# Attention of the second layer: scores and context products for two key tiles in a row, four exponential buffers, and the last group's output taken tile by tile

## The chip, the cores and the metric

The kernel runs on the eight cores of one Trainium2 chip. A core has a TensorE (PE, with its weight loads PEld), a VectorE (DVE), a ScalarE (ACT), a GpSimd (POOL), a SyncE that issues DMAs (SP), and PSUM, a memory of 8 banks of 512 f32 columns into which TensorE writes. Each of the four sequences of 1024 tokens is shared by two cores; both cores of a pair hold all 1024 tokens as keys and compute 512 of them as queries, every second tile of 128. The time is that of the slowest core, in microseconds (us). The change is judged on the median of several runs.

## The reference

Two layers, each `x = x + attention(layernorm(x)) + ffn(layernorm(x))`, on `x` of 4 x 1024 x 256. The feed-forward part of layer 0 is a soft tree of depth 8, that of layer 1 a mixture of 8 experts (top 2) with a shared one. The change touches only the attention of layer 1 and the output product behind it:

```python
kqv = x @ W_kqv + b_kqv                                # 16 heads of 16
scores = jnp.einsum('bhtd,bhsd->bhts', Q, K)           # causal
attn = jax.nn.softmax(scores / jnp.sqrt(dk), axis=-1)
out = jnp.einsum('bhts,bhsd->bhtd', attn, V)
return out @ W_o + b_o                                 # added to x, then stored
```

## The kernel before, in words

Every engine walks one list of events, `ORDER`, and does its own part of each event; nothing overtakes within an engine, and engines wait for each other on counting semaphores. The last part of the list is written by `attention_order`.

The 16 heads are four groups `g` of four. A group works over the 8 key tiles `n`; key tile `n` is seen by the query tiles from `n // 2` on, so the width of its scores is 512, 512, 384, 384, 256, 256, 128, 128 query columns. For one key tile:

- `S0` and `S1` are the scores of heads 0 and 1, and of heads 2 and 3, laid out as keys x queries. They stand in PSUM banks 0 and 1 (`S0`) and 2 and 3 (`S1`). On even tiles each head gets a second, masking matmul. TensorE may write `S0` of a tile only when ScalarE has done the exponential of `S0` of the tile before (`p_ready`), and `S1` likewise: there is one place for each half.
- ScalarE turns each half into exponentials with one ACTIVATE of two heads, into `PT[n % 2]`.
- `PV` is the context product: four heads, each with 32 columns of the array and 32 partitions of its own in bank 5 (`CTX_BANK`), f32. It needs both exponentials of its tile.
- `CE` copies the summed context out (ACT), `CT` turns it with four transposes, DVE divides by the row sums.

The scores of a key tile are written into the list one tile ahead: step `t` holds `S0` and `S1` of tile `t + 1`, and `PV` of tile `t`.

Meanwhile the row maxima of the *next* group are found, by `find_max`: 24 events `A` (a score product of queries x keys of up to 512 columns, in a ring of the three banks 4, 6, 7, read by a DVE maximum each), two events `N` (DVE alone: it gathers the maxima of two heads and splits them into three bf16 parts, five small instructions), and four events `NT` (four matmuls of TensorE that turn the maxima, and an ACT copy into the rows of `QS`). The group's own `S` needs these rows. Events of `find_max` are dealt out over the steps by `LOAD` and spread between the events of a step; they are used up in tile 5 of group 2. Group 3 has none beside it.

At the end the context of the four groups is multiplied by `W_o` in two halves of 128 rows. `O1` turns a half (4 transposes, ACT copies the f32r high part), `O2` takes the low part (DVE), `O3` is the product of one half, three matmuls of 256 columns for each of the 4 query tiles, and `O4` adds it to `xs` (DVE). The first half, of groups 0 and 1, goes in between the tiles of group 3, in banks 6 and 7; the second needs group 3, and stands at the very end, followed by the stores (`SP`).

## Time and profile before

| | |
|---|---|
| median of 3 runs | 373.43 us (372.63 to 373.92) |
| profiled execution | 372.84 us |
| its span, slowest core (core 1) | 371.1 us |
| spans of the eight cores | 366.6 to 371.1 us |
| PE / DVE / ACT / POOL busy | 80 / 60 / 46 / 32% of the span |
| chain that ended last | PE 53%, DVE 14%, DMA 13%, issue 7%, ACT 6% |

The span is the time from the first to the last instruction of a core; the profiled execution took 1.7 us more than its slowest core's span. Busy shares are averages over very different stages, and the change lies in the last 90 us alone. A start in a view of the timeline is in us from the core's first instruction; the end of a matmul is modelled, so what a matmul costs TensorE is read from one start to the next. Between brackets stands how long the engine was idle and what ended it.

### The profile page before, as it was taken

How to read it: one execution, taken by the hardware profiler on the slowest of the kernel's cores; microseconds unless marked ns; L12 is line 12 of the kernel's file. 1: busy time of each engine (PE TensorE's matmuls, PEld its weight loads, DVE VectorE, ACT ScalarE, POOL GpSimd, SP SyncE). 2: the span in 40 equal slices, each digit the busy share in tenths (PEclk: the TensorE clock that was granted, in tenths of full speed). 3: DMA queues.
4: the chain of work that ended last, by engine and by line, in shares of the span. 5: the costliest groups of instructions: out<-in, count | busy, mean ns of one | idle time of the engine just before them, and what ended most of it. 6: DMA issues, size and time to landing. Idle time of an engine off the chain costs nothing.

```text
span 371.1 us, 6132 instructions; the slowest of 8 cores (366.6 to 371.1 us)
## 1 busy us (share of the span) xinstructions
PE 295.4 (80%) x2228; PEld 223.8 (60%) x2228; DVE 223.3 (60%) x466; ACT 171.3 (46%) x322; POOL 117.0 (32%) x207
## 2 busy tenths in 40 slices
PE   1271591978498387999999999999988989898984
PEld 0260591977497287777887888966654444444353
DVE  4381381886367473375478598579675768776023
ACT  3151075365284423054464366334134657566760
POOL 4055044023807372246266653434450000000000
PEclk9997597798589776699999999999999999999996
DMA  8489868868846977105253336990005900000001
GB/s 163 97 199 179 167 102 202 172 154 146 182 72 107 223 167 135 43 4 132 71 139 115 114 95 184 193 283 31 0 0 97 174 7 4 0 2 0 2 2 57
DMA packets 81408, 39.09 MB, mean 105 GB/s; under 512 B 58037, under 2 KB 76090, under 8 KB 80994
## 3 DMA queue, kind: packets, MB, share of 16 engines
q1 hardware_dynamic: 78850, 34.99, 44.0%
q10 hardware_dynamic: 2304, 3.67, 3.5%
q8 instruction: 18, 0.29, 0.3%
q0 software_dynamic: 224, 0.03, 0.2%
q14 instruction: 12, 0.10, 0.1%
HBM read 29.32 MB, written 9.22 MB: 104 GB/s over the span
## 4 chain that ended last, share of the span: by engine, by line
PE 53%; DVE 14%; DMA 13%; issue 7%; ACT 6%; SPq 5%; POOL 1%; ACTq 1%; POOLq 0%
PE PS L1113 27%; DMA scr_qk<-piece 6%; PE PS L1312 5%; PE PS L1275 4%; PE PS L1299 4%; DMA piece<-scr_qk 4%; PE PS L1171 3%; DVE nmp L902 3%; DVE piece L732 2%; PE PS L1190 2%; SPq L524 2%; ACT piece L958 2%; DMA piece<-in_b_o 1%; PE PS L1284 1%; PE PS L1191 1%
## 5 line engine op out<-in xcount | busy, mean ns | idle before, releaser
L1113 PE MATMUL PS<-xb,piece 128*128 128x512 f32 (+1 forms) x336 | 81.8, 391 | 8.4 <-DVE xb L732 8.1
L1113 PEld LDWEIGHTS PS<-xb,piece 128*128 128x128 f32 x336 | 59.7, 208 | 18.6 <-DVE xb L732 8.5
L902 DVE TENSOR_REDUCE nmp<-PS 128x1 f32<-128x512 f32 (+1 forms) x96 | 53.4, 595 | 26.2 <-PE PS L1278 23.8
L1093 ACT ACTIVATE piece<-PS 128x1024 f32<-128x1024 f32 (+3 forms) x64 | 42.3, 705 | 18.2 <-PE PS L1302 10.4
L1113 PE MATMUL PS<-piece,piece 128*128 128x512 f32 (+1 forms) x216 | 46.5, 361 | 0.0
L831 DVE TENSOR_REDUCE nm<-PS 128x4 f32<-128x512 f32 x32 | 20.0, 683 | 38.0 <-PE PS L1171 38.0
L1171 PE MATMUL PS<-piece,piece 104*128 104x128 bf16 x128 | 16.8, 297 | 30.7 <-DMA piece<-scr_qk 22.9
L719 POOL TENSOR_TENSOR piece<-piece,piece 128x512 fp32r<-128x512 f32 x20 | 30.1, 1505 | 32.9 <-ACT piece L1059 32.9
L1113 PEld LDWEIGHTS PS<-piece,piece 128*128 128x128 f32 x216 | 35.7, 201 | 4.7
L1171 PEld LDWEIGHTS PS<-piece,piece 104*128 104x128 bf16 x128 | 14.1, 122 | 32.3 <-issue 20.2
L1275 PE MATMUL PS<-piece,piece 103*128 103x512 bf16 (+1 forms) x96 | 31.0, 349 | 1.8 <-DVE nmp L902 1.5
L1299 PE MATMUL PS<-piece,piece 103*128 103x512 bf16 (+3 forms) x128 | 29.0, 300 | 1.7 <-ACT piece L1065 0.9
L1003 ACT ACTIVATE piece<-PS 128x512 f32<-128x512 f32 x32 | 19.0, 599 | 23.2 <-PE PS L1191 22.2
L715 POOL TENSOR_TENSOR piece<-piece,piece 128x512 f32<-128x512 f32 x16 | 21.2, 1326 | 23.7 <-DVE piece L877 23.7
L1190 PE MATMUL PS<-piece,piece 104*128 104x128 bf16 x128 | 25.1, 289 | 2.2 <-ACT piece L997 2.2
L732 DVE TENSOR_TENSOR piece<-piece,piece 128x128 fp32r<-128x128 f32 (+3 forms) x26 | 20.4, 810 | 9.7 <-ACT piece L1032 9.5
L1312 PE MATMUL PS<-piece,piece 128*32 128x512 f32 (+3 forms) x256 | 24.7, 444 | 0.3 <-ACT piece L1093 0.3
L1191 PE MATMUL PS<-piece,pick 128*128 128x128 bf16 x128 | 24.7, 258 | 0.0
L1275 PEld LDWEIGHTS PS<-piece,piece 103*128 103x128 bf16 x96 | 9.3, 97 | 23.0 <-DVE nmp L902 13.4
L1054 ACT ACTIVATE piece<-PS 128x512 f32<-128x512 f32 x20 | 11.9, 597 | 24.0 <-PE PS L1113 21.9
L646 POOL TENSOR_TENSOR rstd<-var,half 128x1 f32<-128x1 f32 (+2 forms) x11 | 7.1, 644 | 49.8 <-DVE var L742 49.7
L1190 PEld LDWEIGHTS PS<-piece,piece 104*128 104x128 bf16 x128 | 15.6, 122 | 3.8 <-issue 3.8
(150 smaller groups left out, 525.1 us busy)
## 6 DMA issues: line engine op xcount, KB each, us to landing
scr_qk<-piece SPq DMA_DIRECT2D x8, 384.0 KB, 6.8
piece<-scr_qk SPq DMA_DIRECT2D x16, 192.0 KB, 3.8
piece<-in_w_gate SPq DMA_DIRECT2D x10, 256.0 KB, 3.2
piece<-in_w_up SPq DMA_DIRECT2D x10, 256.0 KB, 4.0
piece<-in_w_down SPq DMA_DIRECT2D x10, 256.0 KB, 4.5
piece<-scr_qk SPq DMA_DIRECT2D x16, 128.0 KB, 3.9
piece<-scr_v SPq DMA_DIRECT2D x8, 256.0 KB, 3.6
piece<-scr_cmb ACTq DMA_DIRECT2D x8, 256.0 KB, 3.3
```

The costliest lines, as they stand in the source:

```text
L715: G.tensor_tensor(h, h, cb[r % 2], ALU.mult).then_inc(s["hf_ready"], 1)
L719: G.tensor_tensor(HR[n % NHR][:, 1, :], HS[n % NHS], HR[n % NHR][:, 0, :].bitcast(F32), ALU.subtract).then_inc(s["hlow_ready"], 1)
L732: return V.tensor_tensor(to, whole, high.bitcast(F32), ALU.subtract)
L902: V.tensor_reduce(nmp[:, hh, i, part:part + 1], PS[:, BANK[event], 0:a_width(i, part)], AX.X, ALU.max).then_inc(s["a_maxed"], 1)
L1093: A.activation(PT[n % 2][:, 2 * p:2 * p + 2, 0:w], PS[:, 2 * p:2 * p + 2, 0:w], ACT.Exp, scale=SCALE).then_inc(s["p_ready"], 1)
L1113: last = M.matmul(to, left(a, k), right(z, k), start=start and n == 0, stop=stop and n + 1 == len(passes))
L1171: last = M.matmul(PS[:, BANK[event], c * P:(c + 1) * P], quad_columns(QS0, ROWS_0, n, c), quad_columns(KS0, ROWS_0, n, c), start=True, sto ...
L1190: M.matmul(to, quad_columns(KS0, ROWS_0, n, c), quad_columns(QS0, ROWS_0, n, c), start=True, stop=False)
L1191: last = M.matmul(to, pick[:, Q4 * c + b:Q4 * c + b + 1].to_broadcast([P, P]), nrT[j % 2], start=False, stop=True)
L1275: last = M.matmul(PS[:, BANK[event], 0:w], QS[g][0:ROWS_1, hh, i * P:(i + 1) * P], KS[g][0:ROWS_1, hh, part * C:part * C + w], start=True, ...
L1299: last = M.matmul(PS[:, hh, 0:C - q0], KS[g][0:ROWS_1, hh, n * P:(n + 1) * P], QS[g][0:ROWS_1, hh, q0:C], start=True, stop=not own)
L1312: last = M.matmul(PS[32 * hh:32 * hh + 32, CTX_BANK, q0:C], vaug[:, n, g * G4 + hh, :], PT[n % 2][:, hh, 0:C - q0], start=n == 0, stop=n = ...
```

## The change

The list is written by pairs of tiles. An even step `t` now holds the scores of tiles `t + 2` and `t + 3`, an odd step the context products of tiles `t - 1` and `t`. `PT` has four buffers, and the exponential of a tile waits for the context product four tiles earlier. The wait of `S0` and `S1` for the exponential of the tile before, the three banks of `A`, and the shares of `find_max` in each step stay.

In group 3 the context product goes to two banks: columns of query tiles 0 to 2 (`CUT` = 384) to bank 5, those of query tile 3 to bank 6. No key tile after 5 reaches query tiles 0 to 2, so their context is taken out after tile 5 (`CEq`, `CTq`, `O1q`, each with index 0), and that of query tile 3 after tile 7 (index 1). The output product is no longer cut in halves: `O3q` does, for one query tile, the bias and both halves, 7 matmuls of 256 columns, all four of them at the end, each in a bank of its own, with one addition and one store for each.

```diff
@@ -206,7 +205,15 @@
 LEAD = 8
-OUTPUT = [[("O1", 0, 0), ("O2", 0, 0)], [], [("O3", 0, 0)], [("O4", 0, n) for n in range(OWN)]]
+LASTG = NG - 1
+PTS = 4
+
+
+BATCH = (range(0, OWN - 1), range(OWN - 1, OWN))
+CUT = BATCH[1][0] * P
+OUTPUT = {2: [("O1", 0, 0)], 5: [("CEq", 0, 0)], 6: [("CTq", 0, 0)], 7: [("O1q", 0, 0)]}
+AFTER = [("CEq", 0, 1), ("O3q", 0, 0), ("CTq", 0, 1), ("O3q", 0, 1), ("O1q", 0, 1), ("O3q", 0, 2), ("O3q", 0, 3)]
+CTXQ_BANK, TURN_BANK, CROSS_BANK, OUT_BANKS = (5, 6), (7, 3), (4, 4), (0, 1, 2, 7)
 LOAD = (45, 45, 36, 36, 25, 25, 15, 15)
...
@@ -214,25 +221,26 @@
     steps = [(g, t) for g in range(NG) for t in range(TB)]
     maxima = [e for g in range(1, NG) for e in find_max(g)]
     per_group, at = len(maxima) // (NG - 1), LEAD
-    order, end = [("S0", 0, 0), ("S1", 0, 0)] + [("YT", 0, j) for j in range(OWN)], []
+    scores = lambda k: [(e, *steps[k]) for e in ("S0", "S1")] if k < len(steps) else []
+    order, end = scores(0) + scores(1) + [("YT", 0, j) for j in range(OWN)], []
     for k, (g, t) in enumerate(steps):
         upto = min(len(maxima), LEAD + per_group * g + per_group * sum(LOAD[:t + 1]) // sum(LOAD))
         found, at = maxima[at:upto], max(at, upto)
-        cut = [len(found) * m // 4 for m in range(5)]
-        main = [(e, *steps[k + 1]) for e in ("S0", "S1") if k + 1 < len(steps)] + [("PV", g, t)]
+        main = scores(k + 2) + scores(k + 3) if t % 2 == 0 else [("PV", g, t - 1), ("PV", g, t)]
         to = order if g < NG - 1 else end
-        for m in range(4):
-            to += found[cut[m]:cut[m + 1]] + main[m:m + 1]
+        for m in range(len(main)):
+            to += found[len(found) * m // len(main):len(found) * (m + 1) // len(main)] + main[m:m + 1]
+        if not main:
+            to += found
         if t == 1 and g > 0:
             to.append(("CT", g - 1, 0))
-        if t == TB - 1:
+        if t == TB - 1 and g < LASTG:
             to.append(("CE", g, 0))
-        if g == NG - 1 and 2 <= t < 2 + len(OUTPUT):
-            to += OUTPUT[t - 2]
-    end += [("CT", NG - 1, 0), ("O1", 0, 1), ("O2", 0, 1), ("O3", 0, 1)] + [("O4", 0, OWN + n) for n in range(OWN)]
-    return order, end
+        if g == LASTG:
+            to += OUTPUT.get(t, [])
+    return order, end + AFTER
 def orders():
...
@@ -417,7 +425,7 @@
         free[0] = experts_at
         KS += [take([G4, T], BF16) for _ in range(2)]
         QS += [take([G4, C], BF16) for _ in range(2)]
-        PT = [take([G4, C]) for _ in range(2)]
+        PT = [take([G4, C]) for _ in range(PTS)]
         ctxN = take([OWN, D])
         CA = take([C])
         cT = [take([2, C], F32R) for _ in range(KD)]
...
@@ -1087,19 +1101,28 @@
                     A.copy(QS[g][ROWS:ROWS + MAXR, n, :], PS[ROWS:ROWS + MAXR, BANK[event], :]).then_inc(s["nr_ready"], 1)
                 elif kind in ("S0", "S1"):
                     p, w = int(kind[1]), C - n // 2 * P
-                    if p == 0 and g * TB + n >= 2:
-                        act.wait_ge(s["pv_done"], g * TB + n - 1)
+                    if p == 0 and g * TB + n >= PTS:
+                        act.wait_ge(s["pv_done"], g * TB + n - PTS + 1)
                     act.wait_ge(s["s_scored"], 2 * (g * TB + n) + p + 1)
-                    A.activation(PT[n % 2][:, 2 * p:2 * p + 2, 0:w], PS[:, 2 * p:2 * p + 2, 0:w], ACT.Exp,
+                    A.activation(PT[n % PTS][:, 2 * p:2 * p + 2, 0:w], PS[:, 2 * p:2 * p + 2, 0:w], ACT.Exp,
                                  scale=SCALE).then_inc(s["p_ready"], 1)
                 elif kind == "CE":
                     act.wait_ge(s["pv_done"], (g + 1) * TB)
                     if g > 0:
                         act.wait_ge(s["ctxT_done"], g)
                     A.copy(CA, PS[:, CTX_BANK, :]).then_inc(s["c_evac"], 1)
+                elif kind == "CEq":
+
+                    act.wait_ge(s["pv_done"], LASTG * TB + 2 * BATCH[n][-1] + 2)
+                    if n == 0:
+                        act.wait_ge(s["ctxT_done"], LASTG)
+                    A.copy(CA[:, columns(n)], PS[:, CTXQ_BANK[n], columns(n)]).then_inc(s["c_evac"], 1)
                 elif kind == "O1":
-                    act.wait_ge(s["woT_done"], n + 1)
-                    A.copy(cT[n][:, 0, :], PS[:, BANK[event], :]).then_inc(s["wohigh_ready"], 1)
+                    act.wait_ge(s["woT_done"], 1)
+                    A.copy(cT[0][:, 0, :], PS[:, BANK[event], :]).then_inc(s["wohigh_ready"], 1)
+                elif kind == "O1q":
+                    act.wait_ge(s["woT_done"], n + 2)
+                    A.copy(cT[1][:, 0, columns(n)], PS[:, CROSS_BANK[n], columns(n)]).then_inc(s["wohigh_ready"], 1)
         @block.tensor
...
@@ -1308,31 +1331,46 @@
                         pe.wait_ge(s["v_evac"], TB)
                         if g > 0:
                             pe.wait_ge(s["c_evac"], g)
-                    for hh in range(G4):
-                        last = M.matmul(PS[32 * hh:32 * hh + 32, CTX_BANK, q0:C], vaug[:, n, g * G4 + hh, :],
-                                        PT[n % 2][:, hh, 0:C - q0], start=n == 0, stop=n == TB - 1)
+                    pieces_ = [(CTX_BANK, q0, C, TB)]
+                    if g == LASTG:
+
+                        pieces_ = [(CTXQ_BANK[0], q0, CUT, TB - 2)] * (q0 < CUT) + [(CTXQ_BANK[1], CUT, C, TB)]
+                    for bank, q_from, q_to, steps in pieces_:
+                        for hh in range(G4):
+                            last = M.matmul(PS[32 * hh:32 * hh + 32, bank, q_from:q_to], vaug[:, n, g * G4 + hh, :],
+                                            PT[n % PTS][:, hh, q_from - q0:q_to - q0], start=n == 0, stop=n == steps - 1)
                     last.then_inc(s["pv_done"], 1)
                 elif kind == "CT":
                     pe.wait_ge(s["c_evac"], g + 1)
                     for j in range(OWN):
                         last = M.transpose(PS[:, BANK[event], j * P:(j + 1) * P], CA[:, j * P:(j + 1) * P], ident[:, :])
                     last.then_inc(s["ctxT_done"], 1)
+                elif kind == "CTq":
+                    pe.wait_ge(s["c_evac"], LASTG + n + 1)
+                    if n == 1:
+                        pe.wait_ge(s["p_ready"], 2 * NG * TB)
+                    for j in BATCH[n]:
+                        last = M.transpose(PS[:, TURN_BANK[n], j * P:(j + 1) * P], CA[:, j * P:(j + 1) * P], ident[:, :])
+                    last.then_inc(s["ctxT_done"], 1)
                 elif kind == "O1":
-                    pe.wait_ge(s["cn_done"], NG // KD * (n + 1))
+                    pe.wait_ge(s["cn_done"], NG // KD)
                     for j in range(OWN):
-                        last = M.transpose(PS[:, BANK[event], j * P:(j + 1) * P], ctxN[:, j, n * P:(n + 1) * P], ident[:, :])
+                        last = M.transpose(PS[:, BANK[event], j * P:(j + 1) * P], ctxN[:, j, 0:P], ident[:, :])
                     last.then_inc(s["woT_done"], 1)
-                elif kind == "O3":
+                elif kind == "O1q":
+                    pe.wait_ge(s["cn_done"], LASTG + n + 1)
                     pe.wait_ge(s["wolow_ready"], n + 1)
-                    if n > 0:
-                        pe.wait_ge(s["p_ready"], 2 * NG * TB)
-                    for j in range(OWN):
-                        if n == 0:
-                            bias(output(j, n), BO, D)
-                        three(output(j, n), lambda a, k: cT[k][:, a, j * P:(j + 1) * P], lambda z, k: wo_r[:, z, k, :], n > 0,
-                              blocks=[n]).then_inc(s["wo_done"], 1)
-            pe.wait_ge(s["wo_added"], KD * OWN)
+                    for j in BATCH[n]:
+                        last = M.transpose(PS[:, CROSS_BANK[n], j * P:(j + 1) * P], ctxN[:, j, P:2 * P], ident[:, :])
+                    last.then_inc(s["woT_done"], 1)
+                elif kind == "O3q":
+                    pe.wait_ge(s["wolow_ready"], 2 if n in BATCH[0] else 3)
+                    pe.wait_ge(s["p_ready"], 2 * NG * TB)
+                    bias(output(n), BO, D)
+                    three(output(n), lambda a, k: cT[k][:, a, n * P:(n + 1) * P], lambda z, k: wo_r[:, z, k, :],
+                          False).then_inc(s["wo_done"], 1)
+            pe.wait_ge(s["wo_added"], OWN)
 # ---- launch: eight cores; the host only lays out
```

What the list makes of TensorE is seen in three places. In the rows, `piece39_88`, `piece73_122` and `piece74_123` are keys and `piece41_90`, `piece75_124` and `piece76_125` queries; `piece42_91` is the values; `piece77_126` to `piece80_129` are the buffers of `PT`; `ident` and `identb` are unit matrices.

**Place 1: TensorE at the end of group 1, where the first tiles of group 2 are scored.** Before:

```order
L1299 MATMUL PS<-piece75_124,piece73_122 128x512
L1302 MATMUL PS<-mask_k,identb 128x128
L1299 MATMUL PS<-piece75_124,piece73_122 128x512
L1302 MATMUL PS<-mask_k,identb 128x128
L1312 MATMUL PS<-piece78_127,piece42_91 32x128 x4
L1275 MATMUL PS<-piece74_123,piece76_125 128x512
L1278 MATMUL PS<-mask_q,identb 128x128
L1275 MATMUL PS<-piece74_123,piece76_125 128x512
L1299 MATMUL PS<-piece75_124,piece73_122 128x512 x2
L1275 MATMUL PS<-piece74_123,piece76_125 128x256
L1278 MATMUL PS<-mask_q,identb 128x128
L1299 MATMUL PS<-piece75_124,piece73_122 128x512 x2
```

The same place in the changed kernel:

```order
L1322 MATMUL PS<-piece75_124,piece73_122 128x512
L1325 MATMUL PS<-mask_k,identb 128x128
L1298 MATMUL PS<-piece74_123,piece76_125 128x512
L1322 MATMUL PS<-piece75_124,piece73_122 128x512
L1325 MATMUL PS<-mask_k,identb 128x128
L1322 MATMUL PS<-piece75_124,piece73_122 128x512
L1325 MATMUL PS<-mask_k,identb 128x128
L1322 MATMUL PS<-piece75_124,piece73_122 128x512 x2
L1298 MATMUL PS<-piece74_123,piece76_125 128x512
L1301 MATMUL PS<-mask_q,identb 128x128
L1322 MATMUL PS<-piece75_124,piece73_122 128x512 x2
```

Before, the masked scores of `S1` (the first four rows) are followed by a context product and two `A`, and then come the unmasked `S0` and `S1` of the next tile. Now the unmasked `S0` of the next tile follows right behind the masked `S1`, with no context product between.

**Place 2: TensorE between two context products of group 2.** Before, the last rows ahead of the product of tile 1, and that product:

```order
L1299 MATMUL PS<-piece75_124,piece73_122 128x384
L1302 MATMUL PS<-mask_k,identb 128x128
L1299 MATMUL PS<-piece75_124,piece73_122 128x384
L1302 MATMUL PS<-mask_k,identb 128x128
L1284 MATMUL PS<-identb,ns 3x128 x4
L1312 MATMUL PS<-piece78_127,piece42_91 32x512 x4
```

In the changed kernel, from the product of tile 0 to that of tile 1:

```order
L1340 MATMUL PS<-piece77_126,piece42_91 32x512 x4
L1307 MATMUL PS<-identb,ns 3x128 x4
L1298 MATMUL PS<-piece74_123,piece76_125 128x256
L1301 MATMUL PS<-mask_q,identb 128x128
L1298 MATMUL PS<-piece74_123,piece76_125 128x512
L1340 MATMUL PS<-piece78_127,piece42_91 32x512 x4
```

The scores between the two products have moved away, and an `NT` and two `A` stand there.

**Place 3: TensorE in the last tiles of group 3.** Before, from the product of tile 5 on:

```order
L1312 MATMUL PS<-piece78_127,piece42_91 32x256 x4
L1299 MATMUL PS<-piece76_125,piece74_123 128x128 x4
L1312 MATMUL PS<-piece77_126,piece42_91 32x128 x4
L1312 MATMUL PS<-piece78_127,piece42_91 32x128 x4
L1318 MATMUL PS<-ident,piece80_129 128x128 x4
L1324 MATMUL PS<-ident,piece79_128 128x128 x4
L1113 MATMUL PS<-wo_r,piece82_131 128x256 x12
```

In the changed kernel, from the last scores on:

```order
L1322 MATMUL PS<-piece76_125,piece74_123 128x128 x4
L1340 MATMUL PS<-piece77_126,piece42_91 32x128 x8
L1340 MATMUL PS<-piece78_127,piece42_91 32x128 x8
L1353 MATMUL PS<-ident,piece82_131 128x128 x3
L1340 MATMUL PS<-piece79_128,piece42_91 32x128 x4
L1340 MATMUL PS<-piece80_129,piece42_91 32x128 x4
L1365 MATMUL PS<-ident,piece81_130 128x128 x3
L1140 MATMUL PS<-bias_r,ones_r 128x256
L1136 MATMUL PS<-wo_r,piece83_132 128x256 x3
L1136 MATMUL PS<-wo_r,piece84_133 128x256 x3
L1353 MATMUL PS<-ident,piece82_131 128x128
L1140 MATMUL PS<-bias_r,ones_r 128x256
```

The turn of query tiles 0 to 2 (L1353, three transposes) now stands ahead of the products of tiles 6 and 7, and 28 matmuls of 256 columns stand behind them where 12 stood.

## Rows read from the trace of the kernel before

**Rows 1.** Spans of the cores: the slowest, and its mean granted clock

```profile
core 1: 371.1 us, clock 0.907
```

**Rows 2.** Windows of core 1: busy time of each engine, clock, DMA

```profile
core 1: us, PE busy (x) PEld busy (x) DVE busy (x) ACT busy (x) POOL busy (x), PEclk, DMA share, GB/s
302.00:323.00 21.00, 18.77 (x180) 8.97 (x172) 15.63 (x38) 13.30 (x21) 0.00 (x0) 1.00 0.01 2
344.00:361.00 17.00, 15.94 (x154) 7.66 (x152) 2.88 (x7) 11.90 (x20) 0.00 (x0) 1.00 0.01 2
364.00:367.00 3.00, 1.60 (x8) 1.47 (x8) 1.11 (x2) 0.59 (x1) 0.00 (x0) 0.50 0.00 0
```

**Rows 3.** Groups by line and form, 281 to 361 us: TensorE in NT

```profile
L1284 PE MATMUL PS<-identb,ns 128*3 128x128 bf16 x48 | 4.6, 218 | 6.7 <-DVE ns L758 5.1 <-DVE nmp L902 1.6
```

**Rows 4.** Timeline of TensorE in group 1 (start, us, instructions, idle before)

```profile
305.62 0.38 PE L1275 MATMUL PS<-piece,piece 103*128 103x512 bf16 x1
305.84 0.59 PE L1299 MATMUL PS<-piece,piece 103*128 103x512 bf16 x2
306.27 0.27 PE L1275 MATMUL PS<-piece,piece 103*128 103x256 bf16 x1
...
306.87 0.38 PE L1275 MATMUL PS<-piece,piece 103*128 103x512 bf16 x1
307.18 1.06 PE L1312 MATMUL PS<-piece,piece 128*32 128x512 f32 x8
308.18 0.39 PE L1275 MATMUL PS<-piece,piece 103*128 103x512 bf16 x1
...
310.78 0.22 PE L1284 MATMUL PS<-identb,ns 128*3 128x128 bf16 x1 [0.53 <-DVE nmp L902]
...
319.99 0.38 PE L1284 MATMUL PS<-identb,ns 128*3 128x128 bf16 x4 [1.69 <-DVE ns L758]
```

**Rows 5.** Timeline of TensorE one group later

```profile
331.70 0.22 PE L1284 MATMUL PS<-identb,ns 128*3 128x128 bf16 x1 [0.53 <-DVE nmp L902]
```

**Rows 6.** Timeline of TensorE in layer 0: context products in a row

```profile
108.77 1.08 PE L1199 MATMUL PS<-piece,piece 128*32 128x128 f32 x32
```

**Rows 7.** Timeline of TensorE and ScalarE, start of group 3

```profile
344.51 0.38 PE L1299 MATMUL PS<-piece,piece 103*128 103x512 bf16 x1
...
345.06 0.38 PE L1299 MATMUL PS<-piece,piece 103*128 103x512 bf16 x1
...
345.32 1.94 ACT L1093 ACTIVATE piece<-PS 128x1024 f32<-128x1024 f32 x2 [0.68 <-PE PS L1302]
...
346.40 0.61 PE L1299 MATMUL PS<-piece,piece 103*128 103x512 bf16 x2 [0.27 <-ACT piece L1093]
...
347.31 0.60 PE L1299 MATMUL PS<-piece,piece 103*128 103x512 bf16 x2 [0.31 <-ACT piece L1093]
```

**Rows 8.** Timeline of VectorE in group 1: maxima around N

```profile
308.66 0.69 DVE L902 TENSOR_REDUCE nmp<-PS 128x1 f32<-128x512 f32 x1 [0.62 <-PE PS L1278]
...
310.31 1.61 DVE L902 TENSOR_REDUCE nmp<-PS 128x1 f32<-128x256 f32 x3
...
318.11 0.69 DVE L902 TENSOR_REDUCE nmp<-PS 128x1 f32<-128x512 f32 x1 [0.23 <-PE PS L1278]
```

**Rows 9.** Timeline of ScalarE in group 1: copy of NT

```profile
320.41 0.58 ACT L1087 CAST piece<-PS 3x512 bf16<-3x512 f32 x1 [1.42 <-PE PS L1284]
```

**Rows 10.** Timeline from the first output product to the last addition

```profile
356.42 0.38 PE L1117 MATMUL PS<-bias_r,ones_r 128*128 128x256 f32 x1
...
358.39 0.23 PE L1299 MATMUL PS<-piece,piece 103*128 103x128 bf16 x1
...
360.63 0.43 PE L1312 MATMUL PS<-piece,piece 128*32 128x128 f32 x8 [0.34 <-ACT piece L1093]
361.12 0.59 ACT L1099 COPY piece<-PS 128x512 f32<-128x512 f32 x1 [0.55 <-PE PS L1312]
...
365.53 2.93 PE L1113 MATMUL PS<-wo_r,piece 128*128 128x256 f32 x12 [1.40 <-DVE piece L732]
...
368.50 0.42 DVE L929 TENSOR_TENSOR xs<-PS,xs 128x256 f32<-128x256 f32 x1 [0.21 <-PE PS L1113]
```

More of the change, by code:

```diff
@@ L275 @@
 KEPT = {("G", 0, 0): [0], ("U", 0, 0): [1], ("G", 0, 1): [2], ("D", 0, 0): range(ACC, ACC + KD), ("PV", 0, 0): [CTX_BANK],
-        ("O3", 0, 0): [OUT_BANK, OUT_BANK + 1]}
+        ("PV", LASTG, 0): [CTXQ_BANK[1]], ("CTq", 0, 0): [TURN_BANK[0]]}
 def share_banks():
@@ L501, in build @@
         by_quarter = lambda k: cS[:, :, k, :].rearrange("p c (t b) -> p c t b", b=Q4)
-        output = lambda j, k: PS[:, OUT_BANK + j // 2, j % 2 * D:(j % 2 + 1) * D] if k == 0 else PS[:, j, 0:D]
+        output = lambda j: PS[:, OUT_BANKS[j], 0:D]
+        columns = lambda b: slice(BATCH[b][0] * P, (BATCH[b][-1] + 1) * P)
         in_quads = lambda a: a.rearrange("p (c t) -> p c t", c=Q4)
@@ L625, in _ @@
                             sp.dma_start(dst[ROWS:ROWS_1, :, :], src.unsqueeze(1).to_broadcast([MAXR + OWN, G4, w])).then_inc(stack[g_], 16)
-                elif kind == "O4" and n >= OWN:
+                elif kind == "O3q":
                     sp.wait_ge(s["wo_added"], n + 1)
-                    sp.dma_start(out.rearrange("(n p) d -> p n d", p=P)[:, n - OWN, :], xs[:, n - OWN, :]).then_inc(s["stored"], 16)
+                    sp.dma_start(out.rearrange("(n p) d -> p n d", p=P)[:, n, :], xs[:, n, :]).then_inc(s["stored"], 16)
             sp.wait_ge(s["stored"], OWN * 16)
```

31 lines of the change are left out of this document (18 added, 13 removed).

## The prediction

> **What bounds the kernel now.** I read the spans first. The slowest is core 1 with 371.1 us [rows 1], so its trace is the one that counts, and 372.84 us, the profiled execution's own time, is the base of the sum. Then the windows of the attention stage. In a stretch as long as one group, TensorE is busy 18.77 of 21 us, VectorE 15.63 and ScalarE 13.30; in group 3, which has no maxima beside it, it is TensorE 15.94 of 17 and ScalarE 11.90 [rows 2]. So TensorE bounds the stage, and the change is worth what it does to TensorE's order and to TensorE's waits. A group takes 20.92 us: its first wait comes at 310.78 and, one group later, at 331.70, each time 0.53 us [rows 4, 5]. The reader is to see that the waits are few and regular. In the three groups with maxima, TensorE idles 1.6 us in all for the maxima's DVE reads (3 x 0.53) and 5.1 us for the DVE chain ahead of `NT` (3 x 1.69) [rows 3, 4]: 2.22 us per group, and almost nothing for ScalarE. That is the cover which the old order gives: between `S0` of a tile and `S0` of the next there stand `S1`, a context product and some `A`.
>
> **What pairing removes.** A context product has a price beside its work. From an `A` of 512 columns to the product is 0.31 us where the same `A` ahead of scores takes 0.22 (305.62 to 305.84), and the product takes 1.00 us (307.18 to 308.18) [rows 4]. Sixteen such blocks of 128 columns in layer 0 show the work alone: 32 recorded matmuls of 128 columns take 1.08 us, 8 take 0.43, so four heads by 128 columns cost (1.08 - 0.43) / 3 = 0.22 us [rows 6, 10], four times that 0.87. So each product between full-width matmuls pays 0.09 going in and 0.13 coming out, 0.22 us, and two that really follow each other save that once. The Trainium skill (TensorEngine Tiling (Array Packing), Key Properties) states it as a rule: changing the tiling mode drains TensorE, using another tile of the same mode does not. By that rule, 32 products in 16 pairs would give back 16 x 0.22 = 3.5 us, and the trace's two prices agree with a drain. But the rows of place 2 decide how often it applies: between the two products of a pair stand an `NT` and two `A`, full-width matmuls. Only where the maxima are used up do two products touch: the last two pairs of group 2 and the four of group 3, 6 x 0.22 = 1.3 us. In the rest nothing is saved.
>
> **What pairing adds.** `S0` and `S1` still have one place each in PSUM, and `S0` of the second tile of a pair must wait for the exponential of the first. Group 3's start shows that loop bare: `S0` starts at 344.51, its exponential at 345.32, the next `S0`, which waited for it, at 346.40, the next `S1`, which waited for the second exponential, at 347.31: 1.89 and 2.80 us after the first `S0` [rows 7]. Masked scores of 512 columns take 0.55 us (344.51 to 345.06 [rows 7]), unmasked 0.43 (305.84 to 306.27 [rows 4]). I lay the new order over these, block by block, for a group with maxima:
> - Tiles 0 and 1 of the next group scored (place 1): `S0` 0.55, `A` 0.22, `S1` 0.55 = 1.32, so TensorE waits 0.57; then 0.43 and a masked `A` 0.28 bring it to 2.60, and it waits 0.20. Together 0.77, new.
> - Tiles 2 and 3, 384 columns, three `A` between: the same count gives about 0.3, new (an estimate: exponentials shorter by a quarter).
> - Products of tiles 0 and 1: the `N` in this block holds VectorE. Ahead of an `N` the last maximum starts at 308.66 and the next one behind it at 310.31, 1.65 later [rows 8]. In the new order three `A` stand ahead of the first product and two behind it, all in the same three banks; the two behind find their banks still unread. I get 0.08 + 0.45 + 0.39 = 0.9, where 0.53 was.
> - The second `N`: `NT` starts 1.88 us after the last maximum has started (318.11 to 319.99 [rows 4, 8]). Before, two short scores lay in between, wait 1.69. Now the product of tile 3 (0.87) and a score (0.23) do, but the last maximum starts half a microsecond later, since two `A` come together behind the product: 0.5 + 1.88 - 0.87 - 0.23 = 1.3. And behind `NT`, `S1` of tile 7 waits for an exponential that now stands behind ScalarE's copy of `NT`, 0.58 us [rows 9]: about 0.45, new, since no product lies between any more.
>
> The sum is 0.77 + 0.3 + 0.9 + 0.1 + 1.3 + 0.45 = 3.8 us (0.1 for tiles 4 and 5), against 2.22. Laid out from start to start, the same walk gives a period of 22.1 us against 20.92, that is 1.2; the two ways differ by small waits of before that no row names, and I take 1.4 per group. Three groups: 4.2. In group 0 the four `YT` no longer stand between tiles 0 and 1, which uncovers another 0.4. Less the one pair that touches, 0.2: **groups 0 to 2, +4.4 us** (bounds: +1.5 if only the 0.77 is real and the `NT` waits fall as computed; +6 if all of 1.6 is and more of the exponentials get late).
>
> **Group 3 and the end.** Before: from 344.51 to the end of the last addition, 368.50 + 0.42 = 368.92 [rows 7, 10], 24.4 us. Now, with no `A` for cover: scores 5.3, products of tiles 0 to 5 with their switches 4.5, the last pair of group 2 0.65, `CT` and `O1` 1.1, and waits for exponentials in each pair: 0.79 + 0.49, then 0.27 + 0.70 + 0.37 (behind the copy of `CE`), 0.55 + 0.27, 0.43 + 0.16, together 4.0. That makes 15.6 us to the end of the product of tile 5. Before, the attention part with the output products of the first half (356.42 to 358.39, 1.97 us [rows 10]) took 16.5 to the end of tile 7 (360.63 + 0.43). From there the chain through `CEq`, `CTq`, `O1q` to the first `O3q`: before, from the copy at 361.12 to the product at 365.53 it is 4.41 us [rows 10]; with three tiles instead of four in each step I take 3.9, copy start included. The products of tiles 6 and 7 lie beside it. Then 28 matmuls of 256 columns and two short turns. Their price hangs on the clock. The last 12 took 365.53 to 368.1, 0.21 each, at a granted clock of 0.50, the 1.2 GHz level [rows 2, 10]; 16 in the midst of group 3 took 1.97 us, 0.12 each, at the full level. So 3.7 or 6.4 us, then 0.83 for the last addition as before. Sum: 15.6 + 3.9 + 3.7 + 0.8 = 24.0 or 15.6 + 3.9 + 6.4 + 0.8 = 26.7. The clock fell before when TensorE had short work between long waits, and it will have the same around `CTq` and `O1q`, but then it has dense work again. I take 25.6, nearer the low level: **+1.2 us** (bounds -0.4 and +2.3). The early take-out of three query tiles is hidden beside tiles 6 and 7 for under 1 us only, since those tiles are narrow; moving the first half's product from the middle to the end costs it back. Four `PT` buffers cost nothing and free nothing: ScalarE never waited for them.
>
> Sum: 372.84 + 4.4 + 1.2 = 378.4 us. The median of the runs shown, 373.43, is 0.6 above the profiled execution; I forecast **378.6 us**.
>
> **The rivals.**
> - *The waits go where the cover grows (faster).* Place: the DVE chain ahead of `NT`. If it is covered by the product of tile 3 altogether (wait 1.69 to 0.5) and the second scores find their exponentials done, each group gains 0.5 to 1.5, touching pairs 1.3, and the end 0.4: about 370 us. If even the pairs with an `A` between paid one switch only, 3.5 us instead of 1.3, 368. For it: 5.1 us of waits do stand there [rows 3]. Against it: the loop of 1.89 us [rows 7] is longer than the 1.32 us of work put into it. It decides if that loop is under 1.3 us. Chance 0.15.
> - *The two sides cancel*, or TensorE's queue hides half of what I counted: 372.3 to 374.5 us. Chance 0.09.
> - *The clock falls inside group 3.* TensorE would be busy there about 12 of 16 us instead of 15.94 of 17 [rows 2]. At the lower level its scores and products, 10 us, take twice that, partly in the waits: 5 us more, 384 us. The granted clock held 1.00 through all of the stage so far, with waits of 1.69. Chance 0.08.
> - *As forecast, slower*: 375 to 382 us, chance 0.68.
>
> **How the numbers follow.** What a measurement here can tell from no change is about 0.3%, 1.1 us. Faster by more holds the first rival, 0.15, and a little of the second, 0.16; within it most of the second, 0.08; slower the rest, 0.76. The likeliest case has its own range of 375 to 382; reaching to the cancelling case and leaving out the first rival and the last, it is 372.6 to 382.0.
>
> **What the changed profile would show.** TensorE's scores waiting for ScalarE's exponential in groups 0 to 2, 0.5 to 0.6 us at the second `S0` of each group's first pair (0.8 in groups 0 and 3); a period of 22.1 us from `NT` to `NT`; the long `NT` wait near 1.3 instead of 1.69; two `A` after the first product waiting 0.4 us each for VectorE; in group 3 about 4 us of waits for exponentials; a last stretch of 28 matmuls that begins some 1.5 us after the product of tile 7 and starts at 1.2 GHz. I am wrong if the second `S0` of a pair does not wait, if `A` and products arrange themselves so that VectorE's chain is hidden, or if products with an `NT` or `A` between them pay no second switch.

## The result, and the profile after

The changed kernel takes 377.76 us (median of 6 runs, 375.94 to 378.19; one, at 395.81, was disturbed and is left out of the comparison), the kernel before 373.83 beside it. The ratio is **1.011**, with a 95% interval of 1.0074 to 1.0147: slower by 3.9 us, against 378.6 us and slower in the forecast. The profiled execution took 377.65 us; its slowest core is core 3.

The first view is the list of spans with the mean granted clock. The reader is to see that the slowest core is not the typical one: core 3 has the lower clock of the two.

```profile
core 2: 375.0 us, clock 0.932
core 3: 375.8 us, clock 0.923
```

I measured the same three lengths on every core in every run: from the first 512-column score of a group to that of the next, and from the start of group 3 to the end of the last addition (the end, for short). On core 2 the rows of TensorE are these, one for each group, and the last addition on VectorE:

```profile
282.89 0.38 PE L1322 MATMUL PS<-piece,piece 103*128 103x512 bf16 x1 [0.90 <-ACT piece L1079]
...
304.53 0.39 PE L1322 MATMUL PS<-piece,piece 103*128 103x512 bf16 x1
...
327.10 0.39 PE L1322 MATMUL PS<-piece,piece 103*128 103x512 bf16 x1
...
348.78 0.39 PE L1322 MATMUL PS<-piece,piece 103*128 103x512 bf16 x1
...
372.30 0.42 DVE L943 TENSOR_TENSOR xs<-PS,xs 128x256 f32<-128x256 f32 x1 [0.50 <-PE PS L1136]
```

Groups 0 to 2 take 21.64 + 22.57 + 21.68 = 65.89 us, the same within 0.02 on seven cores. Before, core 1 has 20.82 + 20.93 + 19.97 = 61.72. So **the groups cost +4.2 us**. The end takes 372.72 - 348.78 = 23.94 us on seven cores, where core 1 before has 24.41 [rows 7, 10]: **the end gives back 0.5** (0.35 against the 24.3 of most cores before). Together that is +3.7 to +3.8, near the +3.9 of the medians.

That is the price of the new order at the full clock, and core 1 is the only core before that kept it. The seven others took 63.2 us in groups 0 to 2, since their clock fell there once (last section); after the change seven cores kept the clock. From such a core before to such a core after, groups and end together grew by 89.8 - 87.5 = 2.3 us only. How much of the medians' 3.9 us goes by the one price and how much by the other, one profiled execution of each kernel doesn't settle, since the time is that of the core that ends last.

Where the groups' time went is in TensorE's waits, from the start of group 0 to that of group 3 (columns: line that waits, what it waits for, us in total, times, longest). Before, core 1:

```profile
PE PS L1284 <- DVE ns L758: 5.1, 3, 1.7
PE PS L1284 <- DVE nmp L902: 1.6, 3, 0.5
```

After, core 2 (L1307 is `NT`, L1322 the scores, L1298 `A`):

```profile
PE PS L1307 <- DVE ns L767: 3.4, 3, 1.1
PE PS L1322 <- ACT piece L1107: 2.0, 5, 0.6
PE PS L1298 <- DVE nmp L911: 1.4, 6, 0.3
```

The 1.7 us ahead of the second `NT` became 1.1, the 0.5 us ahead of the first went, and two kinds of wait are new: scores for the exponential, and `A` for the maxima. The timeline of TensorE in group 1 shows them in order:

```profile
305.80 0.22 PE L1325 MATMUL PS<-mask_k,identb 128*128 128x128 bf16 x1
306.43 0.61 PE L1322 MATMUL PS<-piece,piece 103*128 103x512 bf16 x2 [0.41 <-ACT piece L1107]
...
312.81 1.07 PE L1340 MATMUL PS<-piece,piece 128*32 128x512 f32 x8
313.86 0.39 PE L1307 MATMUL PS<-identb,ns 128*3 128x128 bf16 x4
314.46 0.28 PE L1298 MATMUL PS<-piece,piece 103*128 103x256 bf16 x1 [0.21 <-DVE nmp L911]
...
315.06 0.39 PE L1298 MATMUL PS<-piece,piece 103*128 103x512 bf16 x1 [0.26 <-DVE nmp L911]
...
323.52 0.38 PE L1307 MATMUL PS<-identb,ns 128*3 128x128 bf16 x4 [1.12 <-DVE ns L767]
```

The two lists sum to 6.7 us before and 6.8 after, so they don't show the loss of 4.2: an end of a matmul is modelled, and a short stall vanishes in it. From start to start more is seen: the masked `S1` at 305.80 takes 0.06 and the next score starts at 306.43, 0.57 later than it could. Summed over group 1, what TensorE spends beyond the columns that it streams went from 4.8 to 6.5 us, while the streaming itself stayed at 16.1 (an estimate: all columns of a group, at 0.21 us for 512 of bf16 and 0.22 for a context product of 128).

Core 3 is the slowest because its granted clock fell at two places where the others kept 1.00:

```profile
347.96:350.40 2.44, 2.33 (x13) 0.92 (x10) 0.00 (x0) 1.10 (x2) 0.00 (x0) 0.50 0.02 7
368.00:370.00 2.00, 2.00 (x9) 2.00 (x10) 0.11 (x1) 0.00 (x0) 0.00 (x0) 0.50 0.00 0
370.00:372.00 2.00, 2.00 (x16) 2.00 (x14) 1.26 (x5) 0.27 (x1) 0.00 (x0) 0.77 0.19 66
```

The first fall cost it 1.05 us (0.43 ahead of the start of group 3 and 0.62 behind it, read at the copy of the context), the second 1.16; its end took 25.72 us.

### The profile page after: what moved, and what is told of

It reads as the page before. It is cut to its first block, busy times and chain, and to the rows that moved or that the text cites. A ratio compares the mean times of both kernels' runs of the same rounds, so it can differ in the third digit from the quotient of the medians.

```text
span 375.8 us, 6228 instructions; the slowest of 8 cores (368.8 to 375.8 us)
## 1 busy us (share of the span) xinstructions
PE 296.5 (79%) x2276; PEld 223.1 (59%) x2276; DVE 218.9 (58%) x465; ACT 171.2 (46%) x324; POOL 117.7 (31%) x207
## 4 chain that ended last, share of the span: by engine, by line
PE 45%; DVE 14%; DMA 13%; SPq 10%; ACT 8%; issue 8%; POOL 1%; ACTq 1%; POOLq 0%
PE PS L1136 23%; DMA scr_qk<-piece 7%; DMA piece<-scr_qk 6%; ACT piece L1107 4%; DVE nmp L911 4%; PE PS L1340 4%; PE PS L1322 4%; PE PS L1298 3%; PE PS L1194 3%; SPq L533 2%; DVE piece L741 2%; SPq L559 2%; PE PS L1213 2%; PE PS L1214 1%; SPq L552 1%
## 5 line engine op out<-in xcount | busy, mean ns | idle before, releaser
L1136 PE MATMUL PS<-xb,piece 128*128 128x512 f32 (+1 forms) x336 | 80.8, 389 | 9.2 <-DVE xb L741 8.8
L1107 ACT ACTIVATE piece<-PS 128x1024 f32<-128x1024 f32 (+3 forms) x64 | 41.3, 705 | 17.8 <-PE PS L1325 17.2
L1136 PE MATMUL PS<-piece,piece 128*128 128x512 f32 (+1 forms) x216 | 44.6, 349 | 0.0
L1136 PEld LDWEIGHTS PS<-piece,piece 128*128 128x128 f32 x216 | 34.0, 189 | 4.8
L1194 PEld LDWEIGHTS PS<-piece,piece 104*128 104x128 bf16 x128 | 14.0, 120 | 37.3 <-issue 25.1
L1322 PE MATMUL PS<-piece,piece 103*128 103x512 bf16 (+3 forms) x128 | 30.7, 310 | 5.8 <-ACT piece L1107 3.9
L1298 PE MATMUL PS<-piece,piece 103*128 103x512 bf16 (+1 forms) x96 | 30.5, 348 | 3.2 <-DVE nmp L911 2.9
L741 DVE TENSOR_TENSOR piece<-piece,piece 128x128 fp32r<-128x128 f32 (+3 forms) x26 | 22.4, 887 | 11.7 <-ACT piece L1046 9.5
L1322 PEld LDWEIGHTS PS<-piece,piece 103*128 103x128 bf16 x128 | 10.0, 99 | 22.2 <-ACT piece L1107 13.6
L1340 PE MATMUL PS<-piece,piece 128*32 128x128 f32 (+3 forms) x304 | 23.1, 405 | 0.0
L1298 PEld LDWEIGHTS PS<-piece,piece 103*128 103x128 bf16 x96 | 9.1, 97 | 17.0 <-DVE nmp L911 9.8
```

What stands on the lines that cost most here:

```text
L741: return V.tensor_tensor(to, whole, high.bitcast(F32), ALU.subtract)
L1107: A.activation(PT[n % PTS][:, 2 * p:2 * p + 2, 0:w], PS[:, 2 * p:2 * p + 2, 0:w], ACT.Exp, scale=SCALE).then_inc(s["p_ready"], 1)
L1136: last = M.matmul(to, left(a, k), right(z, k), start=start and n == 0, stop=stop and n + 1 == len(passes))
L1194: last = M.matmul(PS[:, BANK[event], c * P:(c + 1) * P], quad_columns(QS0, ROWS_0, n, c), quad_columns(KS0, ROWS_0, n, c), start=True, sto ...
L1298: last = M.matmul(PS[:, BANK[event], 0:w], QS[g][0:ROWS_1, hh, i * P:(i + 1) * P], KS[g][0:ROWS_1, hh, part * C:part * C + w], start=True, ...
L1322: last = M.matmul(PS[:, hh, 0:C - q0], KS[g][0:ROWS_1, hh, n * P:(n + 1) * P], QS[g][0:ROWS_1, hh, q0:C], start=True, stop=not own)
```

## The experiments

Ratios are to the kernel before, with 95% intervals. Lengths are of a core whose granted clock stayed at 1.00 in the group, as on core 1 before and core 2 after; with a star the clock fell in it on all eight cores. Ends are given likewise, and as a range where none or few of the cores kept the clock there.

| kernel | ratio | groups 0, 1, 2 | sum | end |
|---|---|---|---|---|
| before | 1 | 20.82, 20.93, 19.97 | 61.7 | 24.3 to 24.8 |
| changed | 1.011 (1.0074 to 1.0147) | 21.64, 22.57, 21.68 | 65.9 | 23.94 |
| new end alone | 0.9933 (0.9898 to 0.9968) | 20.81, 20.92, 19.98 | 61.7 | 21.51 |
| pairs alone | 1.0096 (1.0066 to 1.0126) | 21.64, 22.58, 21.68 | 65.9 | 24.6, 25.9 |
| scores two ahead, no pairs | 1.0139 (1.0089 to 1.0189) | 21.44, 21.43, 20.99 | 63.9 | 24.1 to 25.0 |
| products touch | 1.0149 (1.0111 to 1.0187) | 21.40, 23.54*, 22.10* | 67.0* | 24.47 |
| cover between | 1.0126 (1.007 to 1.0182) | 22.12, 22.87, 21.84 | 66.8 | 23.94 |
| exponential per head | 1.0033 (0.9994 to 1.0072) | 21.05, 21.92, 21.02 | 64.0 | 23.83 |
| pairs, rows later | 1.0049 (1.002 to 1.0078) | 20.34, 21.27, 21.69 | 63.3 | 23.94 |
| pairs, rows later, per head | 0.9978 (0.9945 to 1.0012) | 19.74, 20.60, 21.03 | 61.4 | 23.85 |
| new end, no pairs, rows later | 0.9805 (0.9766 to 0.9844) | 19.26, 19.38, 19.98 | 58.6 | 21.52 |
| the same, all rows late | 0.9784 (0.9737 to 0.9831) | 19.13, 19.22, 19.28 | 57.6 | 21.53 |

### Each part alone

The changed kernel with the order of before, tile by tile, and the new end:

```diff
-        main = scores(k + 2) + scores(k + 3) if t % 2 == 0 else [("PV", g, t - 1), ("PV", g, t)]
+        main = scores(k + 1) + [("PV", g, t)]
```

> The order of before in groups 0 to 2, tile by tile, and unpaired scores in group 3; only the new end is kept (query tiles 0 to 2 taken out after key tile 5, output product of 4 x 7 matmuls at the end, four exponential buffers). Theory A (what costs is the pair of scores: one PSUM place for each half, so the second tile's scores wait for the first tile's exponentials): from the first scores of group 0 to those of group 3 as before, 61.7 us on a core whose clock does not drop (65.9 in the changed kernel), and from there to the last addition about 2 us less than the 23.9 of the changed kernel, since group 3 gets its cover back and 2 us of output product have left the middle: about 371.5 us, 2 us under before. Theory B (the loss sits in the end, 28 matmuls where 12 stood): slower than before, 375 us or more.

The new end is worth 0.7% by itself. Its window from 361 us to the last addition stands at the full clock, on core 0 (on core 2 the clock fell, and the end took 23.1 us):

```profile
361.00:366.24 5.24, 4.06 (x30) 3.67 (x30) 2.86 (x8) 0.51 (x3) 0.00 (x0) 1.00 0.15 53
```

Before, the last 7.4 us up to the last addition ran at a mean granted clock of 0.61 to 0.70 on all eight cores; core 1:

```profile
361.50:368.90 7.40, 4.31 (x20) 3.47 (x20) 3.05 (x7) 0.79 (x2) 0.00 (x0) 0.65 0.10 34
```

The other part: the pairs and the four buffers in the kernel before, with its old end.

> The reverse: tiles in pairs with four exponential buffers as in the changed kernel, but the end of before (output product in two halves, the first in the midst of group 3). Theory A: all of the loss is here: 65.9 us from group 0's first scores to group 3's, and an end of 25 to 27 us instead of 24.4, in all 378 to 380 us. Theory B: as before, 373 to 374.

Groups 0 to 2 take exactly the changed kernel's 65.9 us, so there the pairs are all of the loss. From the first score of group 3 on, the two parts are not separate. With the new end, pairs cost 2.4 us (23.94 - 21.51); with the old one 0.3 (24.6 - 24.3) on the three cores that kept the clock, and 1.6 on the five where it fell (25.9); the 24.3 of before has its last stretch at the lower clock too. Read the other way, the new end gives 2.8 us without pairs (21.51 - 24.3) and 0.7 to 1.9 with them. Path by path the sum is the same: +4.2 + 2.4 - 2.8 = +3.8. But the two ratios by themselves, 0.9933 and 1.0096, would make 1.003 together and not 1.011. A likely reason, not shown by a run, is that the old end has the first half's output product in the midst of group 3, where it covers waits of the pairs.

### What in the pairs costs

Four edits. First, do the products pay for not touching? In an odd step the maxima stand ahead of and behind both products, none between:

```diff
-            for m in range(len(main)):
+        if t % 2:
+            to += found[:len(found) // 2] + main + found[len(found) // 2:]
```

> The changed kernel, but in an odd step half of the maxima's events stand ahead of both context products and half behind both, so that the two products of every pair touch. If a change of tiling mode costs 0.22 us each way, the 9 pairs of groups 0 to 2 that had something between give back 2.0 us, and theory A keeps its waits: about 376 us. Theory C (the loss is VectorE's, maxima that come in clumps and find their banks unread): more clumps of three to six, waits for VectorE of 1 us and more per group added, no gain or slower than 378.

The sum grows by 1.1 us, to 67.0 on core 0, and to 68.3 to 69.4 on the others. I first read this as the switches' gain lost to VectorE's chain. The windows of core 0, group 0 and group 1, say something else (the number behind the busy times is the granted clock):

```profile
280.50:301.90 21.40, 18.07 (x153) 8.94 (x154) 13.06 (x32) 12.60 (x20) 0.00 (x0) 1.00 0.54 117
301.90:325.50 23.60, 20.75 (x176) 9.92 (x174) 15.77 (x37) 13.13 (x21) 0.00 (x0) 0.93 0.01 1
```

In group 0, at full clock, the edit gains 0.24 us (21.40 against 21.64): less than its four saved switches of 0.22, because the wait of `NT` for VectorE's chain grew from 1.12 to 2.00 us. (Ten pairs of groups 0 to 2 had something between their products, not nine.) In group 1 the clock fell behind that wait, on this core and on every other:

```profile
320.56 0.38 PE L1310 MATMUL PS<-identb,ns 128*3 128x128 bf16 x4 [2.00 <-DVE ns L770]
```

So products that touch do save something, and the falls that came with the longer wait cost more than they save. Next, the maxima of an even step as cover for the loop, all between the pair's first and second scores:

```diff
+        if t % 2 == 0 and main:
+            to += main[:2] + found + main[2:]
```

> The changed kernel, but in an even step all of the maxima's events stand between the scores of the pair's first tile and those of its second, where TensorE waits for the exponentials. Theory A: the 0.4 us wait at the second tile of each first pair and the 0.1 to 0.2 us waits of the others disappear, some 0.8 us per group, unless theory C takes it back: three to five maxima in a row have three banks, and TensorE then waits for VectorE, 0.3 us for each from the fourth on. Between 1 us faster and 1 us slower than the changed kernel; the profile should show the wait for the exponential gone and waits for VectorE in its place.

Groups 0 to 2 take 0.9 us more than in the changed kernel. The scores' wait for the exponential fell from 2.0 to 1.5 us, but `A`, now in a row, waits for the three banks, for VectorE and for ScalarE's copy of `NT` (core 2):

```profile
PE PS L1310 <- DVE ns L770: 2.7, 3, 0.9
PE PS L1301 <- DVE nmp L914: 2.6, 9, 0.4
PE PS L1301 <- ACT piece L1104: 1.9, 3, 0.6
PE PS L1325 <- ACT piece L1110: 1.5, 4, 0.6
```

Next, how much is the loop from score to exponential to score? One ACTIVATE for each head, 512 columns instead of 1024, and each head's score waits for its own:

```diff
-                    A.activation(PT[n % PTS][:, 2 * p:2 * p + 2, 0:w], PS[:, 2 * p:2 * p + 2, 0:w], ACT.Exp,
+                    for hh in (2 * p, 2 * p + 1):
+                        A.activation(PT[n % PTS][:, hh:hh + 1, 0:w], PS[:, hh:hh + 1, 0:w], ACT.Exp,
```

> The changed kernel, with ScalarE's exponential one head at a time (512 columns and not 1024) and TensorE's wait for each head by itself. ScalarE has more to do (two of 0.49 us for one of 0.91), but the loop from one tile's scores to the next gets shorter by some 0.4 us. Theory A: the second tile's scores of a pair wait 0.1 to 0.3 us instead of 0.4 to 0.6, and 1 to 2 us of the 6.6 us that the pairs cost in groups 0 to 3 come back. If the waits come from ScalarE's throughput and not from the length of the loop, it is slower than the changed kernel.

1.9 us of the 4.2 come back, and the exponentials' wait is nearly gone from the list while the two others stand unchanged (core 0):

```profile
PE PS L1308 <- DVE ns L767: 3.4, 3, 1.1
PE PS L1299 <- DVE nmp L911: 1.4, 6, 0.3
...
PE PS L1323 <- ACT piece L1108: 0.2, 1, 0.2
```

ScalarE does more for it: 96 exponentials, 33.6 us busy against 31.0 for 48; it had room. The same edit was not run in the unpaired order, whose list has no wait for an exponential between groups 0 and 3.

Last, is it the pairing or the greater distance? The kernel before with four buffers, scores two tiles ahead, and products still one by one:

```diff
-        main = [(e, *steps[k + 1]) for e in ("S0", "S1") if k + 1 < len(steps)] + [("PV", g, t)]
+        main = scores(k + 2) + [("PV", g, t)]
```

> The kernel of before with four exponential buffers and the scores two tiles ahead of the context product instead of one, but tile by tile: no pairs, and the old end. Theory A: the loop from a tile's scores to the next tile's scores has the same cover as before, so the groups take 61.7 us on a core whose clock does not drop, and the ratio is 1.00 (0.997 to 1.003). If the deeper lead or the buffers by themselves cost or gain something (theory D), it shows here, and would have to be taken off what was put down to the pairs.

The distance alone costs 2.2 us in groups 0 to 2 at full clock; that I had not expected. This sum is put together from several cores, as the clock fell somewhere in the three groups on all eight: three took 64.4 to 64.7 us, five 66.0 to 68.1. TensorE's waits on core 0 (L1301 scores, L1286 `NT`):

```profile
PE PS L1286 <- DVE ns L760: 5.0, 3, 1.7
PE PS L1286 <- DVE nmp L904: 2.0, 3, 0.7
...
PE PS L1301 <- ACT piece L1095: 0.9, 2, 0.6
```

The last row is the start of group 0: with two tiles scored at once and no `YT` between them, the same loop is bare (from start to start 1.2 us). Group 0 is longer by 0.6 only, because the first score of the next group now starts ahead of the context product of tile 6 and that work leaves the stretch. The rest, 0.5 us in group 1 and 1.0 in group 2, shows as 0.4 more for the maxima and as small stalls of `A` and scores without a row of their own. Why those grow with the distance stays open.

### The wait that was there before

The largest wait of both kernels is that of `NT` for VectorE's chain. An `NT` need not stand where its rows are found: the group that uses them comes later. The last two `NT` found beside groups 0 and 1 go three places later in the list of the maxima, in the kernel with the new end and no pairs:

```diff
+    for g in range(1, NG - 1):
+        for n in (3, 2):
+            at = maxima.index(("NT", g, n))
+            maxima.insert(at + 3, maxima.pop(at))
```

> The first kernel of this call, with one edit more: the last two NT of groups 1 and 2 stand three places later among the maxima's events, behind a context product and the next group's first maxima. Before, TensorE waited 1.69 us there for the DVE chain. The cover put in is about 1.1 us for each, so the wait falls to about 0.5 in two groups: 2 us less than the first kernel, about 369.5 us. If only the place of the wait moves (banks of the ring held by maxima not yet read), no gain.

1.5 us go out of each of the two groups, more than the 2 us expected for both. Of three long waits one is left, in group 2 (core 2; L1310 is `NT`), and six of the eight cores still lost 0.7 to 1.4 us in group 2 to the clock:

```profile
PE PS L1310 <- DVE ns L770: 1.7, 1, 1.7
PE PS L1310 <- DVE nmp L914: 1.6, 3, 0.5
```

Then the remaining rows too: each group's first `NT` behind the product of tile 1, and the last two of group 3 behind the product of tile 4 and `S0` of tile 6 of group 2.

> The fourth kernel of the first call (tile by tile, the new end, NT late in groups 1 and 2), with the rest of the NT moved behind a context product too: the first NT of each group behind the product of tile 1 (the wait of 0.53 us, three times) and the last two of group 3 behind the product of tile 4 of group 2 (1.69 us, once). With cover from a product in each place: 1.4 us for the three and 1.1 us for the one less, from 80.1 us between group 0's first scores and the last addition to 77.7; and if the clock drops only where TensorE has stood for 1.7 us, no core should drop in groups 0 to 2 any more. Ratio to before 0.97 to 0.975. If the waits only move on to the maxima behind, the ratio stays at 0.98.

This is the best version, 2.2% under the kernel before (368.23 us beside 376.53 on that chip). All eight cores take 57.6 us in groups 0 to 2, within 0.05, and the clock fell in them on none. With the end that makes 79.1 us, where 77.7 were expected: the edit gave 1.0 us and not 2.5, and a wait of 0.9 us for VectorE's chain is left.

Is this wait part of what pairs cost? The first of these edits in the paired order, alone and with the exponential per head:

> The changed kernel with one edit: the last two NT of the rows found beside groups 0 and 1 stand three places later in the list of the maxima, so TensorE does five other blocks ahead of the NT that waits 1.12 us for VectorE, and ScalarE's copy of NT no longer stands ahead of the exponentials of tile 6. Theory (pairing costs by the loop from score to exponential to score, and by nothing that has to do with NT): the 1.1 us go out of groups 0 and 1 as they did in the unpaired order (there 1.5 us each), groups 0 to 2 take 20.4 + 21.4 + 21.7 = 63.5 us where they take 65.9, the end stays 23.9, the ratio to the kernel before is 1.004 to 1.006. Rival (in pairs VectorE is the one that is late, NT only shows it): the wait moves to the next A or NT behind, groups 0 to 2 stay above 65 us and the ratio at 1.010.

> The edit of the later NT and the exponential per head together, in the paired order. If the two costs are separate and add up, groups 0 to 2 take 63.5 - 1.9 = 61.6 us, as long as in the order of before tile by tile (61.7), and the ratio is 0.998 to 1.001: pairs then cost nothing in groups 0 to 2 that the loop and NT don't explain. If pairing has a cost of its own (VectorE's clumps ahead of and behind the context products), they stay above 62.5 us and the ratio above 1.002. By neither do they reach the 58.6 us of the unpaired order with the later NT.

63.3 and 61.4 us, where 63.5 and 61.6 were expected: what the two edits give adds up. The list of the first (core 1) has one long wait left, and the exponentials' wait as it was:

```profile
PE PS L1326 <- ACT piece L1111: 2.0, 5, 0.6
PE PS L1302 <- DVE nmp L915: 1.7, 8, 0.3
PE PS L1311 <- DVE ns L771: 1.1, 1, 1.1
```

But with the same rows moved the unpaired order takes 58.6 us, the paired one 63.3: the difference is 4.7, where without the edit it is 4.2. So the wait of `NT` is no part of what pairs cost. Even with the exponential per head on the paired side alone the difference is 2.8, and that much of the price of pairs no edit has taken away.

## Why the prediction was right, and where it was not

- **Slower, by the groups: right.** +4.4 forecast, +4.2 measured at full clock. The forecast says that the clock had held 1.00 in the whole stage; that was read from core 1, and from one of the seven others to a typical core after the step came to +2.7, because a fall of before went with the change. The mechanism, one place each for `S0` and `S1` and a loop that the new order leaves bare, is shown by the exponential per head: 1.9 us come back when the loop is shorter. The rest is hardly the loop, since 0.2 us of its waits are left in the list: 2.2 us, of which a part comes with the greater distance alone, at full clock. The prediction has those terms as waits for VectorE's maxima and its chain, and the rows above have them too. The chain's wait ahead of the second `NT` got shorter and is no cause. The maxima's waits no run took away by themselves, so that they are a cause is read from the rows and not shown by an edit.
- **The single waits: mostly right in size.** First pair of a group 0.77 forecast; from start to start 0.57 + 0.20 measured (305.80 to 306.43, and 0.20 at the next score). Tiles 2 and 3: 0.3, measured 0.38. Around the first `NT`: 0.9, measured about 0.9 beyond the streaming (0.21 and 0.26 in the brackets). The second `NT`: 1.3, measured 1.12 in the row and 1.27 beyond the streaming from start to start. `S1` of tile 7: 0.45 forecast, 0.21 measured.
- **The period: 22.1 forecast, 22.58 measured** (299.69 to 322.27 on core 3). The walk from start to start came out 0.5 short; the 1.4 per group that I took was nearer to the 1.65 of group 1.
- **Group 0: +1.8 forecast, +0.82 measured, and groups 1 and 2 more than forecast** (+1.65 and +1.70). Here two errors cancel. I counted each group's waits, but the first score of the next group now stands ahead of the product of tile 6, so 0.7 us of work leaves the stretch of group 0 and comes back behind the first score of group 3, where the forecast has it as the last pair of group 2 (0.65).
- **The end: this step failed.** I chose the lower level of the clock for most of the last 28 matmuls and so 25.6 us; seven cores took 23.94 at a granted clock of 1.00. My sum at the full level was 24.0. Its parts: 15.84 us to the copy of the context (364.62 - 348.78; forecast 15.6), 3.57 from there to the first output product at 368.19 (3.9), 4.11 for the 28 matmuls (3.7), 0.42 for the last addition (0.8 with what stands ahead of it). The window shows it:

```profile
366.00:372.00 6.00, 4.70 (x48) 4.02 (x37) 2.83 (x9) 0.91 (x3) 0.00 (x0) 1.00 0.12 43
```

  The waits around `CTq` and `O1q` were there (0.69 and 1.16 us), and the clock fell only on core 3. The forecast for the end was +1.2; it is -0.5 on seven cores, +1.3 on core 3. That core ended last, so the profiled total, 4.8 us above the one of before, came nearer to my 5.6 than the typical core's. This is luck in part: 0.62 of the 1.78 us that core 3 lost in its end came from the fall at the start of group 3, which this step doesn't have. The lower level itself is no rare case: in the six kernels with pairs and the new end, the end took 25.0 to 25.7 us on 1, 0, 4, 2, 4 and 2 of the eight cores.
- **The sum.** 378.4 + 0.6 is 379.0, and I wrote 378.6 without a reason for the difference. From median to median I had forecast +5.2; +3.9 was measured.
- **What pairing removes: right in its main point.** Streaming in group 1 is the same (16.1 us), and an `NT` or `A` between two products has its second switch paid: from the start of the product at 312.81 to `NT` is 1.05, of which 0.87 is columns. Where two touch, the price stands once: tiles 4 and 5 of group 3 take, on core 2, as in layer 0 [rows 6]:

```profile
363.48 1.08 PE L1340 MATMUL PS<-piece,piece 128*32 128x128 f32 x32
```

  The Trainium skill (TensorEngine Tiling (Array Packing), Key Properties) says that a change of tiling mode drains TensorE and another tile of the same mode does not; this row agrees, 16 products in 1.08 us without a gap inside. But the experiment with touching products shows how little of that gain is left when the work of VectorE has to stand aside for it (0.24 us of 0.88 in group 0), and that the clock can take more.
- **The rivals.** The waits that go where cover grows: the wait ahead of `NT` fell by 0.57 us, not by 1.2, and the loop's waits came for it. The fall of the clock inside group 3: it happened on core 3 alone, at its start, and cost 1.05 us, not 5.

## What to carry to other kernels

Before pairing like work, write down each one-place buffer as a loop (here score, exponential, score: 1.89 us) and lay the new work between two uses over it (1.32 us); what is missing is a wait, and more buffers on the other side of the loop do nothing for it. Read where the old order's cover came from, and whether the longest wait that remains is a matter of order alone: moving `NT` events to where their rows are due gave 1.3 to 1.5% over the new end alone, more than either part of the change. When a stretch's price depends on the clock, take the chance of each level from all cores, not from the slowest.

## What the runs showed of the hardware

Before, seven of eight cores took 63.2 us in groups 0 to 2 and not 61.7. On core 2 TensorE's `NT` waited 1.69 us, and then, between 296 and 300 us, the granted clock fell to 0.50, the 1.2 GHz level, at a cost of 1.5 us:

```profile
294.75 0.38 PE L1284 MATMUL PS<-identb,ns 128*3 128x128 bf16 x4 [1.69 <-DVE ns L758]
```

```profile
295.00:296.00 1.00, 1.00 (x17) 0.45 (x14) 0.00 (x0) 0.80 (x2) 0.00 (x0) 1.00 0.00 0
296.00:297.00 1.00, 1.00 (x11) 0.80 (x8) 0.37 (x1) 0.95 (x2) 0.00 (x0) 0.61 0.06 16
297.00:298.00 1.00, 1.00 (x8) 0.58 (x5) 0.47 (x2) 0.38 (x1) 0.00 (x0) 0.50 0.00 0
```

The prediction said that the clock held 1.00 through the whole stage; that was read from core 1 alone. The wait of 1.69 us stands three times on each core before, and a fall came behind 7 of the 24. After the change, with waits of 1.12 us, the clock fell in the stage on one core of eight; with all rows late, and waits of at most 0.9, on none; with touching products, where the wait was 2.0, on all eight in group 1. So a long wait can have a second price, and it is paid on some cores and not on others in the same execution.

The length of one wait doesn't decide it alone. With pairs alone, with cover between and with rows later, the clock fell on two cores of eight each some 3 us into group 0, behind shorter waits that follow each other (0.90, 0.56 and 0.31 us). On core 0 with rows later:

```profile
284.89 0.60 PE L1326 MATMUL PS<-piece,piece 103*128 103x512 bf16 x2 [0.56 <-ACT piece L1111]
286.00:287.00 1.00, 1.00 (x4) 0.59 (x3) 0.00 (x0) 0.79 (x2) 0.00 (x0) 0.50 0.81 180
```

Why one core of eight falls and the next does not, with the same waits, is open.
